# Graph attention with residual and layer norm on eight cores: another order of the cuts at pair changes, tail and start

## What was changed

At a pair change ScalarE cuts both q's first, then O and Wout between the two heads' exponentials, and x last; GpSimd and VectorE follow that order. In the slot g = 15 VectorE takes over the second head's sums, and the third pair's weights are made earlier. At the start VectorE copies x's first half and TensorE runs four more small matmuls.

```diff
         warm_up()
         stage_first_block()
+        keep_warm()                 # WARM_UPS // 2 = 4 matmuls of ident, 128x128
         stage_first_q()
...
 # ScalarE
         cut_wk(1)
-        cut_first_xt(0)
         cut_first_block(0)
...
             if c == 0:
                 cut_q(g, 0)
+                cut_q(g, 1)
                 high_p(i, 0)
                 exps(i, 0)
-                cut_q(g, 1)
-                cut_xn(p - 1)
+                cut_o(p - 2)
+                cut_wo(p - 2, 1)
                 high_p(i, 1)
                 exps(i, 1)
-                cut_o(p - 2)
-                cut_wo(p - 2, 1)
                 make_weights(p - 2)
+                cut_xn(p - 1)
...
         cut_wo(LAST - 1, 1)
-        cut_z(BY_DVE, 0)
         high_p(BY_DVE, 1)
         exps(BY_DVE, 1)
+        cut_z(BY_DVE, 0)
 # GpSimd
             sum_probs(i, 0)
             if c == 0:
+                cut_wo(p - 2, 1)
+            if g < ITEMS - 1:
+                sum_probs(i, 1)
+            if c == 0:
                 cut_xn(p - 1)
-            sum_probs(i, 1)
-            if c == 0:
-                cut_wo(p - 2, 1)
 # VectorE
+        def copy_first_xt():
+            dve.wait_ge(first_xt_in[0], 16)
+            dve.tensor_copy(xa_hi[:, 0:BANK], staging[:, 0:BANK]).then_inc(first_xt_hi[0], 1)
...
         cut_wk(1)
+        copy_first_xt()
         for e in range(T):
...
             if c == 0:
+                turn_sums(p - 2)    # first half of the old gather_sums
                 gather_sums(p - 2)
                 invert_sums(p - 2)
             cut_q(g, 1)
-            cut_p(i, 0)
             if c == 0:
                 cut_o(p - 2)
-            cut_p(i, 1)
+            cut_p(i, 0)
+            if c:
+                cut_p(i, 1)
...
                 add_bias(g, 1)
+                cut_p(i, 1)
                 add_head(p - 2, 0)
...
         cut_q(g, 0)                 # g = 15
-        join_sums(LAST - 1)
+        join_sums(LAST - 1, 0)
+        sum_probs(i, 1)
+        join_sums(LAST - 1, 1)
+        turn_sums(LAST - 1)
         cut_q(g, 1)
...
         gather_sums(LAST - 1)
+        invert_sums(LAST - 1)
+        make_weights(LAST - 1)
         cut_z(i, 1)
...
         shift(BY_DVE + 1, 0)
+        cut_p(BY_DVE, 1)
         cut_z(BY_DVE, 0)
-        cut_p(BY_DVE, 1)
-        invert_sums(LAST - 1)
-        make_weights(LAST - 1)
         for i in range(BY_DVE + 1, ITEMS):
+            if i == BY_DVE + 1:
+                add_head(LAST - 1, 0)
             cut_p(i, 0)
             if i == BY_DVE + 1:
-                for h in range(2):
-                    add_head(LAST - 1, h)
+                add_head(LAST - 1, 1)
```

More of the change, by code:

```diff
@@ L109, in build_program @@
     first_half_filled, first_half_lo = sem("first_half_filled"), sem("first_half_lo")
-    first_xt_hi, first_xt_lo = sem("first_xt_hi"), sem("first_xt_lo")
+    first_xt_hi, first_xt_lo = [sem(f"first_xt_hi{e}") for e in range(T)], sem("first_xt_lo")
     wv_hi_ready, wv_lo_ready = sem("wv_hi_ready"), sem("wv_lo_ready")
@@ L357, in warm_up, with keep_warm @@
                 pe.matmul(ps_m[:, 0:P], ident[:, :], ident[:, :], start=True, stop=True)
+        def keep_warm():
+            for _ in range(WARM_UPS // 2):
+                pe.matmul(ps_m[:, 0:P], ident[:, :], ident[:, :], start=True, stop=True)
         def m_product(c, blocks, out, a, b, e, t, **kw):
@@ L416, in stage_first_q @@
                 pe.wait_ge(block_hi_ready, e + 1)
-                pe.wait_ge(first_xt_hi, e + 1)
+                pe.wait_ge(first_xt_hi[e], 1)
                 for a, b in ((0, 0), (1, 0), (0, 1)):
@@ L437, in stage_q_high @@
                     pe.wait_ge(second_lo_ready, 1)
-                pe.wait_ge(first_xt_hi, T)
+                pe.wait_ge(first_xt_hi[T - 1], 1)
             else:
@@ L742, in cut_first_xt @@
             act.wait_ge(first_xt_in[e], 16)
-            act.activation(xa_hi[:, half], staging[:, half], ACT.Copy).then_inc(first_xt_hi, 1)
+            act.activation(xa_hi[:, half], staging[:, half], ACT.Copy).then_inc(first_xt_hi[e], 1)
         def cut_xt(p):
@@ L1094, in cut_second_block @@
                                      m_hi[:, 0, :, d:2 * d], ALU.mult, ALU.subtract).then_inc(second_lo_ready, 1)
+        def copy_first_xt():
+            dve.wait_ge(first_xt_in[0], 16)
+            dve.tensor_copy(xa_hi[:, 0:BANK], staging[:, 0:BANK]).then_inc(first_xt_hi[0], 1)
         def cut_first_xt(e):
             half = slice(e * BANK, (e + 1) * BANK)
-            dve.wait_ge(first_xt_hi, e + 1)
+            dve.wait_ge(first_xt_hi[e], 1)
             dve.tensor_tensor(xa_lo[:, half], staging[:, half], xa_hi[:, half], ALU.subtract).then_inc(first_xt_lo, 1)
@@ L1264, in sum_probs, with join_sums, turn_sums @@
             dve.tensor_tensor(total, total, prob[:, BANK:WIDE], ALU.add).then_inc(summed[h], 1)
-        def join_sums(p):
-            for h in range(2):
[L1268 to L1272, removed]
+        def join_sums(p, h):
+            total = p_sum[h]
+            dve.wait_ge(summed[h], sums_after(CP * p + CP - 1))
+            dve.tensor_tensor(total[:, 0:R], total[:, 0:R], total[:, R:BANK], ALU.add).then_inc(sums_joined, 1)
+        def turn_sums(p):
             dve.wait_ge(sums_joined, 2 * (p + 1))
@@ L1285, in gather_sums @@
                               ALU.add).then_inc(sum_squares, 1)
+        def gather_sums(p):
             dve.wait_ge(sum_squares, p + 1)
@@ L1428, in _ @@
             cut_q(g, 1)
-            cut_p(i, 0)
             if c == 0:
                 cut_o(p - 2)
-            cut_p(i, 1)
+            cut_p(i, 0)
+            if c:
+                cut_p(i, 1)
             if c == CP - 1:
-                join_sums(p - 1)
+                for h in range(2):
+                    join_sums(p - 1, h)
             add_bias(g, 0)
@@ L1483, in _ @@
         sum_probs(ITEMS - 1, 1)
-        join_sums(LAST)
+        for h in range(2):
+            join_sums(LAST, h)
         cut_z(ITEMS - 1, 1)
+        turn_sums(LAST)
         gather_sums(LAST)
```

## The computation

```python
h, n, d = 8, 2048, 256            # x (2048, 256), adj (2048, 2048), float32
q, k, v = ((x @ W).reshape(h, n, d) for W in (Wq, Wk, Wv))
a = jnp.einsum('hnd,hmd->hnm', q, k) * d ** -0.5 + adj + adj
mask = adj == 0.0
a = softmax(where(mask, -1e6, a), axis=-1)
a = where(mask, 0.0, a)
out = jnp.einsum('hnm,hmd->hnd', a, v).transpose(1, 0, 2).reshape(n, h * d)
return layernorm(x + out @ Wout)
```

## Where the time went without the edit

| what | value |
|---|---|
| time, median of 3 runs | 394.49 us (394.48 to 394.84) |
| profiled execution, its own time | 396.2 us |
| its span on the slowest core (core 7) | 394.4 us, mean granted clock 0.993 |
| spans of the other seven cores | 391.5 to 392.3 us, clock 0.995 to 0.999 |
| TensorE busy, core 7 | 382.2 us, 97% |
| VectorE, ScalarE, GpSimd busy, core 7 | 275.1, 163.8, 191.2 us |
| chain of waits, core 7 | TensorE 79%, VectorE 6%, GpSimd 4%, ScalarE 2% |

### Its profile

The page is one execution under the profiler, slowest core; times in us unless marked ns, Lnnn a source line. Parts: engine busy times, 40 slices in busy tenths (PEclk is TensorE's granted clock), DMA queues, the critical chain, the costliest instruction groups (busy, mean ns, idle before and its releaser), DMA issues.

```text
span 394.4 us, 5749 instructions; the slowest of 8 cores (391.5 to 394.4 us)
## 1 busy us (share of the span) xinstructions
PE 382.2 (97%) x1728; PEld 315.9 (80%) x1728; DVE 275.1 (70%) x364; ACT 163.8 (42%) x191; POOL 191.2 (48%) x115
## 2 busy tenths in 40 slices
PE   6999999999999999899999999999999999999994
PEld 6888888888888888688888888788888888878883
DVE  2679777789687488854647288773737568898764
ACT  3543442364433423544251713717061614667621
POOL 0377853459544515865361804957081722248410
PEclk9899999999999999999999999999999999999998
DMA  7676300010000001100000001110000000100000
GB/s 193 209 217 187 103 0 2 0 53 2 0 2 0 0 2 54 54 28 27 2 0 1 2 0 56 35 47 28 0 2 0 0 2 0 29 0 29 0 0 29
DMA packets 5213, 13.74 MB, mean 35 GB/s; under 512 B 576, under 2 KB 1344, under 8 KB 5184
## 3 DMA queue, kind: packets, MB, share of 16 engines
q1 hardware_dynamic: 4896, 13.11, 10.7%
q10 hardware_dynamic: 288, 0.26, 0.2%
HBM read 13.11 MB, written 0.26 MB: 34 GB/s over the span
## 4 chain that ended last, share of the span: by engine, by line
PE 79%; DVE 6%; issue 5%; POOL 4%; ACT 2%; DMA 2%; DVEq 0%; SPq 0%; ACTq 0%; POOLq 0%
PE ps_o L523 19%; PE ps_ring L494 18%; PE ps_ring L468 18%; PE ps_ring L446 12%; PE ps_ring L458 6%; PE ps_ring L360 2%; DMA staging<-x_first 2%; DVE keymax L1177 1%; DVE logits L1161 1%; POOL logits L998 1%; POOL z_lo L962 1%; PE ps_ring L426 1%; POOL xa_lo L958 1%; PE ps_o L587 1%; ACT p_hi L796 1%
## 5 line engine op out<-in xcount | busy, mean ns | idle before, releaser
L998 POOL TENSOR_TENSOR logits<-logits,maxes 128x1024 f32<-128x1024 f32 x23 | 54.8, 2407 | 83.2 <-DVE keymax L1177 55.8
L811 ACT ACTIVATE z_hi<-ps_ring 128x1024 fp32r<-128x1024 f32 (+1 forms) x35 | 29.2, 854 | 107.9 <-PE ps_ring L494 107.9
L1145 DVE TENSOR_TENSOR qk_lo<-ps_ring,qk_hi 128x1024 fp32r<-128x1024 f32 (+1 forms) x33 | 34.5, 1058 | 47.6 <-ACT qk_hi L780 47.6
L1245 DVE TENSOR_TENSOR z_lo<-ps_ring,z_hi 128x1024 fp32r<-128x1024 f32 (+1 forms) x35 | 34.7, 1007 | 19.7 <-ACT z_hi L811 19.6
L1237 DVE TENSOR_TENSOR p_lo<-logits,p_hi 128x1024 fp32r<-128x1024 f32 x32 | 45.2, 1436 | 4.2 <-ACT logits L801 4.2
L780 ACT ACTIVATE qk_hi<-ps_ring 128x1024 fp32r<-128x1024 f32 (+1 forms) x33 | 28.9, 890 | 37.4 <-PE ps_ring L458 35.7
L1161 DVE TENSOR_TENSOR logits<-ps_ring,bias 128x1024 f32<-128x1024 f32 (+1 forms) x39 | 39.3, 1027 | 7.1 <-PE ps_ring L468 7.0
L796 ACT ACTIVATE p_hi<-logits 128x1024 fp32r<-128x1024 f32 x32 | 33.8, 1056 | 19.8 <-POOL logits L998 10.6
L1177 DVE TENSOR_TENSOR keymax<-keymax,logits 128x512 f32<-128x512 f32 x48 | 35.8, 746 | 6.8 <-DVE logits L1161 4.0
L494 PE MATMUL ps_ring<-p_hi,xa_hi 128*128 128x512 f32 x128 | 39.6, 390 | 0.0
L494 PE MATMUL ps_ring<-p_hi,xa_lo 128*128 128x512 f32 x128 | 39.5, 390 | 0.0
(11 more groups left out here) (186 smaller groups left out, 713.0 us busy)
## 6 DMA issues: line engine op xcount, KB each, us to landing
bias<-adj_t SPq DMA_DIRECT2D x4, 512.0 KB, 8.7
wo_raw<-wout SPq DMA_DIRECT2D x8, 256.0 KB, 3.0
logits<-wv SPq DMA_DIRECT2D x4, 512.0 KB, 4.1
staging<-x_n SPq DMA_DIRECT2D x4, 512.0 KB, 3.7
logits<-wk_t SPq DMA_DIRECT2D x3, 512.0 KB, 9.3
staging<-x_t SPq DMA_DIRECT2D x3, 512.0 KB, 3.3
staging<-x_first SPq DMA_DIRECT2D x2, 256.0 KB, 6.7
logits<-wk_first SPq DMA_DIRECT2D x2, 128.0 KB, 3.4
```

Of the source, the lines that this page charges most:

```text
L998: pool.tensor_tensor(tile, tile, maxes[:, h, :].unsqueeze(1).to_broadcast([P, WIDE // R, R]), ALU.subtract).then_inc(shifted, 1)
L1145: done = dve.tensor_tensor(lo, ps[:, banks, :].rearrange("p t (h r) -> p t h r", h=2), hi, ALU.subtract)
L1245: done = dve.tensor_tensor(lo, ps[:, banks, :].rearrange("p t (k r) -> p t k r", k=2), hi, ALU.subtract)
```

## On the chip

Run time went down by 0.75%.

| | before | after |
|---|---|---|
| time, median | 394.66 us (6 runs) | 391.77 us (6 runs) |
| ratio | | 0.9925, 95% interval 0.9908 to 0.9943 |
| profiled execution, its own time | 396.2 us | 391.45 us |
| spans of the eight cores | 391.5 to 394.4 us | 388.8 to 389.9 us |
| TensorE busy on the slowest core | 382.2 us, 97% | 381.0 us, 98% |

The kernel is faster by about 2.9 us.

What follows compares the result with a forecast made beforehand. The prediction took the kernel as bound by TensorE where the change acts, with only its idle time to win. Its sum was 394.5 - 2.8 (pair changes) - 0.7 (tail) + 0.1 (start) = 391.1 us, range 389.9 to 392.6.

Steps and rivals of the forecast that it cites:

- the pair changes: At both pair changes (c == 0): 1.7 us of TensorE waits go, 0.3 us come back, 1.4 us won, twice, 2.8 us.
- the tail: At the tail, O's wait for VectorE's add_head and low-part gaps: 0.9 us won less 0.2 us, 0.7 us in the sum.
- x's low part: At each pair change GpSimd's low part of x, 2.41 us long, ends within half a us of Y's end: 0.3 us back.
- The strongest rival: At each pair change x's low part holds Z by 2 us, eating the gain: 395.4 us; slower overall got 0.04.
- The three waits: Second pair change, core 0: S 0.65 us, Y 0.35 us, Y's second head 0.7 us; all three should go.
- The forecast gain at O: At the tail O waits some 0.6 us for add_head, beside two 0.26 us gaps; earlier weights win 0.9 us.
- VectorE's added sums: In the slot ahead of the tail: VectorE's added sums cost 0.2 us against the tail's gain.
- The start: At the first q: four warm matmuls, about 0.9 us, fill the gap, 0 to 0.2 us lost; 0.1 us in the sum.

## Review

### Why the time fell by 2.9 us, and where the forecast was off

The forecast was 391.1 us with a range of 389.9 to 392.6; the time is 391.77 us. The side and the mechanism were right, and two terms of the sum were off, in opposite directions: the pair changes won 0.4 us more than counted and the tail came out 1.1 us worse. That they partly cancelled is luck.

**Main cause.** The new order at the two pair changes removed TensorE's waits there. With that order alone the kernel took 391.75 us against 394.57 us, a ratio of 0.993 (0.991 to 0.995). From one pair's Z to the next TensorE needs 90.2 us where it needed 91.8 us, and from the last group of O to Z, where the waits stood, 9.4 us where it needed 11.1 us at both pair changes.

**The pair changes, forecast 1.4 us each: right, a little small.** The stretches that hold them won 1.52 and 1.64 us, the pair changes themselves 1.69 and 1.70 us, nearly all of the 1.7 us of waits that were counted. The forecast set 0.3 us aside for x's low part, which GpSimd now makes last. It ends at 253.71 on core 0, while Y is still running, and Z starts at 253.95: only 0.1 us came back. GpSimd's work was faster than feared. Wout's low part took 1.29 us, as it now starts ahead of VectorE's cut of p; before, it started 0.06 us behind that cut and took 2.30 us. The room is small all the same: with the new order alone, a gap of 0.37 us on ScalarE at the first pair change made Z wait 0.26 us for x's low part on every core. The strongest rival, x's low part holding Z by 2 us, did not come; its 395.4 us stood without a sum, and 2 us against 1.7 us twice makes 395.1 us.

**The three waits as separate prices.** The forecast added them up as 0.65, 0.35 and 0.7 us. These prices hold in one order only. With the second q moved alone S no longer waits, but a pair change costs 0.5 us more than before: the exponentials slip behind that q on ScalarE, GpSimd's sums wait for them, and Wout's low part, behind the sums in GpSimd's queue, holds Y for longer than S had waited. With O and Wout early and the q late 1.05 us are won, the 0.35 and 0.7 us of Y's two waits, and the q then adds the remaining 0.6 us.

**The tail, forecast 0.7 us won: wrong.** It lost 0.44 us between the second pair's Z and the last matmul, and 0.17 us behind that. The forecast gain at O was there (12.80 us down to 11.91 us from the second transpose of keymax to that O). What failed is the cost set against it: 0.2 us, laid on VectorE's added sums, where 1.37 us were lost ahead of the transpose. The sums cost nothing that shows. The weights did it: moved earlier, they stand ahead of the last cut of z, the shift, the last bias and keymax, and keymax releases TensorE's transpose. Moving just the inversion and the weights to a place behind the shifts, where VectorE had waited 1.33 us for ScalarE, brought the two transposes back from 10.96 to 9.55 us apart with the gain at O kept: 1.4 us less than the whole change. Most of the delay was not VectorE's own work: the weights, 128 x 4 numbers, took 1.59 us beside a GpSimd subtraction and 0.16 us where GpSimd was idle. By these numbers the delay would nearly vanish if the subtraction did not stand there; that is an estimate, as no run kept the weights' place and moved the subtraction.

**The start, forecast 0 to 0.2 us lost: right.** From the last matmul of M's first block to the second block 0.05 us were lost, and with the start's changes alone the ratio is 1.000 (0.998 to 1.002). The profiled execution of before had one core whose granted clock was 0.57 from 10 to 14 us, with 4.42 us from the first q to the second block instead of 2.95 us. In the three profiles with the warm matmuls no core shows that, but neither do four others without them, so no run shows what they do for the clock. Comparing the profiled executions alone (396.2 against 391.45 us) would have credited the change with 4.8 us.

**Left open.** The stretch up to the first pair's Z varies between cores from 152.4 to 153.3 us after the change. All of it lies ahead of the pair change, which takes 9.34 to 9.36 us from O's last group to Z on every core. The three cores with the longest stretch show waits of 0.16 to 0.42 us for M's inputs; what sets the rest was not tried. What costs the 0.17 us behind the last matmul is open too.

### What to carry to other kernels

Of waits that follow one another on the bound engine, an earlier one may be worth nothing while a later one can grow to fill its place; find what releases the last wait, and move that, before putting a sum on the first. When work is moved earlier on an engine with idle time, read what stands behind it in that engine's order and whom that releases; the same work put into an idle gap a few instructions later cost nothing. Where VectorE and GpSimd work side by side, order on each engine is not the whole question: even a tiny operation can be held until the neighbour's ends.

### What the hardware showed that was not expected

VectorE and GpSimd held each other until an instruction of the other's ended. The weights (128 x 4) started at 324.56 and ended at 326.15, with GpSimd's subtraction of x running from 323.74 to 326.13; with the tail's changes alone they ran from 328.99 to 330.24, beside a subtraction that ended at 330.21; in the kernel before they ran from 343.76 to 344.28, beside sums that ended at 344.26; alone they took 0.16 us. The other way round, Wout's low part on GpSimd started 0.06 us behind a subtraction of VectorE in the kernel before and took 2.30 us instead of 1.29 us. The Trainium skill, "SBUF — State Buffer", section "SBUF: two separate sides", says that a VectorE operation with two SBUF inputs and a GpSimd operation that reads SBUF take a shared pair of ports as an exclusive lock for a whole instruction, the other one blocking fully. By that rule the weights cannot end before GpSimd's instruction does; the traces agree, as the three ends lie 0.02 to 0.03 us behind it.

With the start's changes alone the transposes of the tail stood 9.95 us apart instead of 9.59 us on every core, though the tail's instructions are the same. VectorE's timeline on core 0 shows a gap between two instructions of its own that was 0.17 us before:

```profile
330.60 1.21 DVE L1170 TENSOR_TENSOR logits<-ps_ring,bias 128x1024 f32<-128x1024 f32 x1
332.33 1.49 DVE L1186 TENSOR_TENSOR keymax<-keymax,logits 128x512 f32<-128x512 f32 x2 [0.53 <-DVE logits L1170]
```

VectorE has one instruction more ahead of it, the copy at the start. With the pair changes alone ScalarE showed a gap of like size, 0.37 us, at the first pair change, again on every core. What makes these gaps was not tried; at some 0.36 us they are as large as several of the terms above.
